# SyncE's large transfers placed around the landing of the rows of maxima, and the router's matmuls in two column groups

### Which function is being tuned?

```python
x = x + xattn(layernorm(x), ctx, ctx, mask, wq, bq, wk, bk, wv, bv, wo, bo)
x = x + ffn(layernorm(x), Wg, W1, W2, W3)

# xattn: 16 heads of 32
scores = einsum('bhqd,bhkd->bhqk', qh, kh) / sqrt(32); scores = where(mask == 0, -1e9, scores)
out = einsum('bhqk,bhkd->bhqd', softmax(scores), vh) @ wo.T + bo

# ffn: 8 experts, capacity = tokens / 8
scores = (x_flat @ Wg.T).T
top_vals, token_idx = top_k(scores, capacity); token_w = softmax(top_vals)
xg = x_flat[token_idx]
h = silu(einsum('eic,ehc->eih', xg, W1)) * einsum('eic,ehc->eih', xg, W3)
y = einsum('eih,ech->eic', h, W2) * token_w[..., None]
out = zeros_like(x_flat).at[token_idx].add(y)
```

### Which lines change?

The router's scores of 256 tokens, which were one accumulation over 256 columns, become two of 128 columns each, in two column groups of TensorE (output partitions 0 and 32), copied by two instructions and stored by two transfers. On SyncE's queue the load of x for the batch after next is issued in unit 5 instead of unit 0; the residual is loaded in the next batch's unit 0 instead of unit 7, with its bias added on GpSimd in units 1 and 2; the spills of k move by one unit; and in units 0, 2 and 6 SyncE waits (`rows_landed`) until the next unit's rows of maxima have landed before it issues the context, residual and mask loads and the stores of the router's scores and the normed tokens.

```diff
--- before.py
+++ after.py
@@ -92,8 +92,9 @@
         bo_row = sb("bo_row", [P, D])
         ident = sb("ident", [P, P])
         mx = sb("mx", [P, QT, HG])
-        rows3 = sb("rows3", [64 + E, QW], F32R)
-        mx_hi, mx_lo, rscore = rows3[0:HG, :], rows3[32:32 + HG, :], rows3[64:64 + E, :]
+        rows3 = sb("rows3", [96 + E, QW], F32R)
+        mx_hi, mx_lo = rows3[0:HG, :], rows3[32:32 + HG, :]
+        rscore = [rows3[64 + 32 * i:64 + 32 * i + E, 0:P] for i in range(2)]
         wg = sb("wg", [P, CT, E])
         ones = sb("ones", [P, DK])
         b_q, b_k, b_v = (sb(f"b_{n}", [P, NG]) for n in "qkv")
@@ -228,7 +229,7 @@
                 "v": lambda: (v_done, of_values(b, t)),
                 "o": lambda: (x2_done, KT * (b - 1) + t + 1),
                 "rt": lambda: (xnT_done, KT * (b - 1) + t + 1),
-                "rs": lambda: (rscore_done, RS * (b - 1) + t + 1),
+                "rs": lambda: (rscore_done, 2 * (RS * (b - 1) + t + 1)),
                 "lt": lambda: (xT_lo_done, KT * (b + 1) + t + 1),
             }[kind]()
 
@@ -319,8 +320,10 @@
                 sp.dma_start(xn_dram[bass.ds(b, 1)].rearrange("o (t p) d -> p (o t) d", p=P), tok2[:, :, :]).then_inc(xn2_out, 16)
 
             def store_router(b, t):
-                sp.wait_ge(rscore_done, RS * b + t + 1)
-                sp.dma_start(router_dram[bass.ds(b, 1), :, t * QW:(t + 1) * QW].rearrange("o e p -> e (o p)"), rscore.bitcast(F32)).then_inc(rscore_out, 16)
+                for i in range(2):
+                    sp.wait_ge(rscore_done, 2 * (RS * b + t) + i + 1)
+                    s = slice(t * QW + i * P, t * QW + (i + 1) * P)
+                    sp.dma_start(router_dram[bass.ds(b, 1), :, s].rearrange("o e p -> e (o p)"), rscore[i].bitcast(F32)).then_inc(rscore_out, 16)
 
             load_x(0)
             load_ctx(0, 0)
@@ -346,56 +349,68 @@
                 spill_k(t, t)
                 spill_q(t, t)
 
+            def rows_landed(unit):
+
+                sp.wait_ge(mx_rows, MX_ROWS * (unit + 2))
+
             def body(b, first, last):
                 for u in range(UNITS):
                     unit = UNITS * b + u
-                    if u in (5, 6, 7) and not last:
-                        spill_k(NG * (b + 1) + u - 5, u - 5)
                     if u % 2 == 0 and not (last and u == 6):
                         stack(NG * b + u // 2 + 1, (u // 2 + 1) % NG)
                     if u == 0:
                         stack_row(b, 1)
+                        if first:
+                            sp.wait_ge(xT_lo_done, KT)
+                            load_x(1)
+                        rows_landed(unit)
                         if not last:
 
-
-                            sp.wait_ge(xT_lo_done, KT * (b + 1))
-                            load_x(b + 1)
                             load_ctx(b + 1, 0)
                             load_ctx(b + 1, 1)
+                        if not first:
+                            load_residual(b - 1)
+                    if u == 1:
+                        spill_k(NG * b + 3, 3)
                     if u == 2:
+                        spill_q(NG * b + 3, 3)
+                        rows_landed(unit)
                         if not last:
                             for t in range(2, CT):
                                 sp.wait_ge(ctx_lo_done, CT * (b + 1) + t - 1)
                                 load_ctx(b + 1, t)
-                        spill_k(NG * b + 3, 3)
-                        spill_q(NG * b + 3, 3)
+                            load_keep(b + 1)
                     if u == 3 and not first:
                         store_x2(b - 1, 0)
                         store_x2(b - 1, 1)
                     if u == 4 and not first:
                         store_x2(b - 1, 2)
                         store_x2(b - 1, 3)
+                    if u == 5 and b + 2 < B:
+
+                        sp.wait_ge(xT_lo_done, KT * (b + 2))
+                        load_x(b + 2)
                     if u in (5, 6, 7) and not last:
                         spill_q(NG * (b + 1) + u - 5, u - 5)
+                    if u in (4, 5, 6) and not last:
+                        spill_k(NG * (b + 1) + u - 4, u - 4)
                     if u == 6:
                         if not last:
                             stack_row(b + 1, 0)
+                        rows_landed(unit)
+                        if not first:
+                            store_router(b - 1, 0)
+                            store_xn(b - 1)
                     if u == 7:
                         if not first:
+                            store_router(b - 1, 1)
+                            sp.wait_ge(rscore_out, 32 * RS * b)
+                            sp.sem_inc(rscore_seen, 1)
 
                             sp.wait_ge(xn2_out, 16 * b)
                             sp.wait_ge(xnT_done, KT * b)
-                        load_residual(b)
-                        if not first:
-                            store_router(b - 1, 1)
-                    if u == 2 and not last:
-                        load_keep(b + 1)
-                    if u == 6 and not first:
-                        store_xn(b - 1)
-                        store_router(b - 1, 0)
-                    if u == 7 and not first:
-                        sp.wait_ge(rscore_out, 16 * RS * b)
-                        sp.sem_inc(rscore_seen, 1)
+                        if last:
+                            load_residual(b)
 
             over_batches(sp, B, body)
 
@@ -408,7 +423,7 @@
             sp.wait_ge(x2_out[0], 32 * B)
             sp.wait_ge(x2_out[1], 32 * B)
             sp.wait_ge(xn2_out, 16 * B)
-            sp.wait_ge(rscore_out, 16 * RS * B)
+            sp.wait_ge(rscore_out, 32 * RS * B)
 
         @block.tensor
         def _(pe):
@@ -447,9 +462,11 @@
                 if kind == "rs":
 
                     pe.wait_ge(xnT_done, KT * (b - 1) + 2 * t + 2)
+
                     for c in range(CT):
-                        last = nc.tensor.matmul(bank[0:E, 0:2 * P].rearrange("e (t p) -> e t p", t=2), wg[:, c, :],
-                                                ctx_f[:, :, c * P:(c + 1) * P], start=(c == 0), stop=(c == CT - 1))
+                        for i in range(2):
+                            last = nc.tensor.matmul(bank[32 * i:32 * i + E, 0:P], wg[:, c, :], ctx_f[:, i, c * P:(c + 1) * P],
+                                                    start=(c == 0), stop=(c == CT - 1), tile_position=(0, 32 * i))
                 else:
                     if kind == "lt":
                         src = tok
@@ -819,8 +836,9 @@
                 elif kind == "rs":
                     dve.wait_ge(job_done, done)
                     if t > 0:
-                        dve.wait_ge(rscore_out, 16 * (RS * (b - 1) + t))
-                    nc.vector.tensor_copy(rscore.bitcast(F32), bank[0:E, 0:2 * P]).then_inc(rscore_done, 1)
+                        dve.wait_ge(rscore_out, 32 * (RS * (b - 1) + t))
+                    for i in range(2):
+                        nc.vector.tensor_copy(rscore[i].bitcast(F32), bank[32 * i:32 * i + E, 0:P]).then_inc(rscore_done, 1)
                 elif kind == "lt":
                     dve.wait_ge(xT_hi_done, KT * (b + 1) + t + 1)
                     s = slice(t * P, (t + 1) * P)
@@ -1024,9 +1042,6 @@
                     for w in OUTPUTS[u]:
                         if not (first and w < 0):
                             output_lo(UNITS * b + w, w % UNITS)
-                    if u == 0 and not first:
-                        for t in range(1, KT):
-                            residual_bias(b - 1, t)
                     if u == 1 and not last:
                         inverse_sigma(0, mv1, KT * (b + 2), rstd1, 4 * (b + 1))
                     if u == 4 and not first:
@@ -1036,13 +1051,20 @@
                         ctx_rest(b + 1, 2)
                         ctx_rest(b + 1, 3)
                     add_up(unit, 0)
+                    if u == 2 and not first:
+                        residual_bias(b - 1, 1)
+                        residual_bias(b - 1, 2)
                     if "a" in table[u] and table[u]["a"][0] == "k":
                         k_rest(group(b, table[u]["a"][1]))
                     if u == 1 and not last:
                         ctx_rest(b + 1, 0)
                         ctx_rest(b + 1, 1)
                     add_up(unit, 1)
-                    if u == UNITS - 1:
+                    if u == 1 and not first:
+                        residual_bias(b - 1, 0)
+                    if u == 2 and not first:
+                        residual_bias(b - 1, 3)
+                    if last and u == UNITS - 1:
                         residual_bias(b, 0)
 
             over_batches(pool, B, body)
```

### Where does the old version spend its time?

One profiled execution on the slowest core, in us unless ns is written; L12 is line 12 of the kernel. 1 busy time (PEld: TensorE's weight loads), 2 busy tenths in 40 slices (PEclk: granted clock), 3 DMA queues, 4 the chain that ended last, 5 costly groups with the idle time before them and its releaser, 6 DMA issues. The chain is left out here.

```text
span 3034.1 us, 46903 instructions
## 1 busy us (share of the span) xinstructions
PE 2838.9 (94%) x17729; PEld 2179.3 (72%) x17729; DVE 1801.2 (59%) x2786; ACT 1300.7 (43%) x2202; POOL 1517.7 (50%) x1004
## 2 busy tenths in 40 slices
PE   5999999999999999999999972699999999999998
PEld 3677777777777777777777741588888888788887
DVE  4776776777677677677677747635343443535331
ACT  2555655565555565556555531222222232222221
POOL 2787777787777778678778652111111111111111
PEclk9999999999999999999999985799999999999999
DMA  5455555546545555454554422123323231323321
GB/s 174 113 151 158 151 144 149 157 137 172 152 117 159 161 143 148 138 172 137 161 146 129 134 83 92 56 56 84 89 61 90 65 97 41 111 54 84 79 42 19
DMA packets 147303, 348.98 MB, mean 115 GB/s; under 512 B 16240, under 2 KB 17520, under 8 KB 140976
## 3 DMA queue, kind: packets, MB, share of 16 engines
q1 hardware_dynamic: 130736, 311.93, 35.2%
q0 software_dynamic: 14336, 33.56, 6.2%
q10 hardware_dynamic: 2048, 1.05, 0.1%
HBM read 227.33 MB, written 117.70 MB: 114 GB/s over the span
## 5 line engine op out<-in xcount | busy, mean ns | idle before, releaser
L659 ACT ACTIVATE probs<-ps_exp 128x512 f32<-128x512 f32 x1024 | 611.2, 599 | 473.9 <-PE ps_exp L490 458.8
L843 DVE TENSOR_REDUCE mx<-ps_max 128x1 f32<-128x512 f32 x1024 | 671.3, 685 | 184.2 <-PE ps_max L480 179.3
L990 POOL TENSOR_TENSOR psumk<-psumk,probs 128x1024 f32<-128x1024 f32 x256 | 612.4, 2392 | 27.9 <-ACT probs L659 1.8
L1688 POOL DMA_INDIRECT out<-y,idx_out x64 | 102.8, 1606 | 920.7 <-DVE y L1584 672.4
L990 POOL TENSOR_TENSOR psumk<-probs 128x1024 f32<-128x1024 f32 x128 | 304.3, 2377 | 368.0 <-PE ps_av L518 341.6
L490 PEld LDWEIGHTS ps_exp<-qs,ks 100*128 100x128 f32 x2048 | 368.6, 191 | 156.2 <-DMA qs<-rows 52.8
L490 PE MATMUL ps_exp<-qs,ks 100*128 100x256 f32 x2048 | 436.4, 296 | 34.5 <-DMA qs<-rows 32.4
L480 PE MATMUL ps_max<-ks,qs 98*128 98x512 f32 x1024 | 401.6, 413 | 15.2 <-DVE mx L843 11.2
L1442 PE MATMUL ps_h<-exT_hi,ew_hi 128*128 128x512 f32 x1024 | 401.9, 392 | 1.5 <-DVE exT_lo L1560 1.5
L1442 PE MATMUL ps_h<-exT_lo,ew_hi 128*128 128x512 f32 x1024 | 399.4, 390 | 0.0
L1442 PE MATMUL ps_h<-exT_hi,ew_lo 128*128 128x512 f32 x1024 | 399.0, 390 | 0.0
(11 more groups left out here) (206 smaller groups left out, 4947.7 us busy)
## 6 DMA issues: line engine op xcount, KB each, us to landing
qs<-q_parts SPq DMA_DIRECT2D x192, 256.0 KB, 4.5
ks<-k_parts SPq DMA_DIRECT2D x192, 256.0 KB, 6.6
w_stage<-in_weights SPq DMA_DIRECT2D x48, 1024.0 KB, 5.0
tok<-in_x SPq DMA_DIRECT2D x32, 1024.0 KB, 7.1
k_parts<-k_st SPq DMA_DIRECT2D x64, 512.0 KB, 2.9
q_parts<-q_st SPq DMA_DIRECT2D x64, 512.0 KB, 6.3
ctx_f<-in_ctx SPq DMA_DIRECT2D x64, 256.0 KB, 7.7
out<-tok SPq DMA_DIRECT2D x64, 256.0 KB, 4.1
```

Of the source, the lines that this page charges most:

```text
L659: nc.scalar.activation(probs[:, kt, h, :], ps_exp[:, h, :], ACT.Exp, scale=SCALE).then_inc(exp_done, 1)
L843: nc.vector.tensor_reduce(out=mx[:, qt, pair:pair + 1], in_=ps_max[:, qt, :], axis=AX_X, op=ALU.max).then_inc(max_done, 1)
L990: nc.gpsimd.tensor_tensor(out=psumk[:, :, :], in0=probs[:, 0] if step == 0 else psumk[:, :, :], in1=probs[:, step + 1], op=ALU.add).then_i ...
L1688: pool.indirect_dma_start(out=out, out_offset=bass.IndirectOffsetOnAxis(ap=idx_out[:, i:i + 1], axis=0), in_=y[:, i % HTT, :], in_offset=N ...
```

### How long did it take before?

| | |
|---|---|
| time, median of 3 runs | 3033.56 us (3032.57 to 3034.28) |
| time of the profiled execution | 3036.09 us |
| span of the profiled execution | 3034.1 us, mean granted clock 0.971 |
| busy over the span | PE 2838.9, PEld 2179.3, DVE 1801.2, ACT 1300.7, POOL 1517.7 us |
| 110 to 1640 us (attention) | PE 1487.61, DVE 1105.60, ACT 889.13, POOL 1171.49 us of 1530; clock 1.00; DMA share 0.52 |
| 1740 to 3034 us (experts) | PE 1178.24, DVE 569.76, ACT 314.25, POOL 235.11 us of 1294; clock 0.94; DMA share 0.28 |

### Faster or slower?

The kernel now needs 1.7% more time.

| | before | after |
|---|---|---|
| median time | 3033.07 us | 3083.45 us (3082.02 to 3086.94) |
| ratio, 95% interval | | 1.0169 [1.0151, 1.0187] |
| span of the profiled execution | 3034.1 us | 3080.3 us |
| 110 to 1640 us: PE busy, granted clock | 1487.61 us, 1.00 | 1447.87 us, 0.97 |
| 110 to 1640 us: DVE, ACT, POOL busy | 1105.60, 889.13, 1171.49 us | 1071.34, 859.30, 1128.13 us |

The account below looks back on a forecast made before the run. The prediction took TensorE to be the limit while attention runs, and subtracted 25 us of waits and 18 us of router matmuls from 3033.6 us, giving about 2991 us, between 2968 and 3020.

Parts of the forecast that it names:

- full granted clock: Attention, about 110 to 1640 us: TensorE is the limit, busy 1487.6 of those 1530 us at full granted clock.
- waits on the rows of maxima: TensorE in attention: 31.3 us idle in 42 waits, three units per batch; moving and holding transfers gains 25 us.
- The step that failed: Attention: time comes off only where TensorE stands still or its own work gets shorter; the change touches both.
- most spills to stay where they were: SyncE's queue: the stack loads and most spills stay, while x's load moves to unit 5; no size given.
- two gains: Whole kernel: 25 us from TensorE's waits and 18 us from the router matmuls, taken off 3033.6 us.
- The router's column groups: Router matmuls on TensorE: two groups of 128 columns halve a 1.9 us job, about 29 us over 32; 18 taken.
- The way to the slower side: Units 2, 3, 5: late context loads, ScalarE standing, x load delaying rows; 64 us lost, about 3054 us; slower 0.08.

### Why was the prediction wrong?

The forecast was 2991 us, 43 us less than before; measured were 3083.45 us, 1.7% more than before.

**The main cause of the outcome.** In unit 6 the change puts the third spill of k ahead of the copies of the next batch's mask rows on SyncE's queue. The spill waits until GpSimd has made the residue of k (what is left of it when its rounded part is taken off), at the end of the unit; the copies, whose source had been ready for 10 us (written by 1266.40, issued at 1277.15), wait behind it; and TensorE, whose first score matmul of the next batch needs them, stands still. In the changed kernel:

```profile
PE ps_max L497 <- DMA ks<-ks: 66.0, 15, 4.7
```

over the span, 15 times 4.4 us. The kernel before had it once, for 1.2 us. With the copies issued ahead of the spill and nothing else altered the kernel took 2982.55 us, ratio to the kernel before 0.9844 [0.9828, 0.9861], and this wait fell to 1.0 us. With that order alone put into the kernel before, it took 3118.28 us in the one run made, 87 us more than before, and the wait was 66.2 us. So the order is both needed and enough; in the changed kernel it costs about 99 us.

**Of these 99 us, 65 are standing still and most of the rest is the clock.** Behind the stall that was read closely TensorE ran for 5.3 us at 0.52 of its full speed, 2.5 us lost; over the 10 us behind each of the 15 stalls the granted clock comes to 37.8 us lost in all, where 99 - 65 leaves 34. Each fall came within a stall of over 4 us or less than 1 us behind it. This is what the Trainium skill describes (TensorE: Matmul & The Clock Gate, HAM oscillation — how this bites in real kernels): a wait for a DMA inside a loop lets the engine fall to the lower clock, and the next stretch of matmuls begins there, every time round. The trace agrees, at 0.52 for 5.3 us after a stall of 4.4 us.

**The kernel before paid for the clock too, a little.** The prediction took attention to run at full granted clock, and the mean is 1.00 when rounded. But behind the four longest of its 42 waits on the rows of maxima, 1.53, 1.63, 1.67 and 1.71 us, the clock fell to 1.2 GHz for about 3.4 us, some 1.7 us lost each time and 7 us in all; behind the others, of up to 1.36 us, it did not fall. One of the four in the kernel before, where TensorE waited 1.53 us until 1274.97 and was busy for 1.47 of the 3 us shown first (columns: us, busy time of PE, PEld, DVE, ACT and POOL with the number of instructions, granted clock, DMA share, GB/s):

```profile
1272.00:1275.00 3.00, 1.47 (x9) 0.89 (x7) 2.35 (x6) 1.65 (x3) 2.86 (x2) 1.00 0.61 216
1275.00:1276.10 1.10, 1.10 (x6) 0.97 (x7) 1.10 (x3) 0.51 (x1) 1.10 (x1) 1.00 0.00 0
1276.10:1279.60 3.50, 3.50 (x12) 2.91 (x11) 1.77 (x4) 1.43 (x4) 3.18 (x3) 0.51 0.00 0
1279.60:1282.00 2.40, 2.40 (x13) 2.02 (x13) 2.21 (x8) 0.79 (x2) 0.31 (x2) 1.00 0.00 0
```

**The step that failed.** The prediction said that time comes off only where TensorE stands still or where its own work gets shorter, took most spills to stay where they were, and added up two gains. In the diff all four spills of k move. It had no term for what the new order of the queue makes late. It read the moves in the diff for the bytes that they take out of the way, and not for the semaphore that each issue waits for and for what stands behind it. The third spill of k went from unit 7 to unit 6, 512 KB, which in bytes is nothing much; what counts is that its wait ends at the end of unit 6, and that 12 KB with a deadline at that very moment came to stand behind it. This could have been read before. Of the waits of SyncE in the kernel before, 110 to 1640 us, those for GpSimd's residue of k are the second in sum:

```profile
SPq L295 <- POOL k_st L973: 400.0, 42, 11.5
```

And that kernel issued that very spill at 1246.37, a microsecond behind the first score matmul of the next batch at 1245.39, while its row copies had gone out at 1236.17, ahead of both.

**The waits on the rows of maxima** were read as 31.3 us in the stretch from 110 to 1640 us, and 25 us of gain were expected from moving and holding the transfers together. (Scaled up to 16 batches, 31.3 x 16/14 is 35.8 us and not the 33 of the prediction; over the whole span the trace has 32.4 us.) That these waits would go held: in the changed kernel 0.2 us of them are left in that stretch. What it brought was less: against the kernel before with the column groups alone (3002.28 us) the moves and the holding together, with the row copies in order, are worth 19.7 us. With the row copies in order, the kernel took 2982.55 us with the holding and 3006.86 us without it: 24.3 us for the holding. The moved transfers took off a part of the wait themselves (31.3 to 22.1 us in the stretch), but the kernel without holding is 4.6 us slower than the one before with the column groups alone, so the moved transfers by themselves brought nothing. It has a new wait, of TensorE on GpSimd's sums, 8.6 us in 14 waits in attention, which is about as much as was gained on the rows. The trace points at the first of the bias additions that the change put into units 1 and 2 of the next batch. In the kernel with the row copies first, it stands directly ahead of the sum that TensorE waits for:

```profile
1042.63 1.31 POOL L995 TENSOR_TENSOR tok<-tok,bo_row 128x512 f32<-128x512 f32 x1
1043.89 2.39 POOL L1008 TENSOR_TENSOR psumk<-psumk,probs 128x1024 f32<-128x1024 f32 x1
...
1046.33 0.64 PE L535 MATMUL ps_av<-psumk,ones 128*32 128x256 f32 x8 [0.58 <-POOL psumk L1008]
```

No kernel was measured with this addition elsewhere, so that it makes the wait is argued and not shown.

**The router's column groups** were put at 29 us by halving a job and then cut to 18, since short pieces with their weight loads were not expected to overlap fully. The mechanism was right and the cut was wrong: the groups alone brought 29.3 us (3002.28 against 3031.62 us, 0.9906 [0.9889, 0.9922]), and a job fell from 1.9 to 1.04 us, a factor of 1.8. By their busy time the 32 jobs make 27 us of that; the waits on the rows of maxima were 3.0 us shorter in that kernel and none was longer than 1.4 us, so a few of the 29.3 us may be theirs. The Trainium skill (TensorE: Matmul & The Clock Gate, Why this matters for your kernels) gives 2.38 times for three column tiles of 32 output rows with 512 columns; two tiles of 8 output rows with 128 columns gave 1.8 times here, somewhat under the number of tiles in both.

**The way to the slower side** that the prediction named had the right sign and the wrong place: the held context loads would come some 8 us after the rows and keep ScalarE, and the load of x in unit 5 would make another unit's rows late, for 3054 us. Neither happened. Held, the context loads of the changed kernel land 2.9 us after issue (median), where it had been 7.7 us in the kernel before, and 6.1 us in the kernel with the transfers in the new places and nothing held:

```profile
ctx_f<-in_ctx SPq DMA_DIRECT2D x64, 256.0 KB, 2.9
```

And with the row copies in order TensorE waited 0.6 us for rows and 0.3 us for ScalarE's exponentials in the whole of attention.

**The steps one by one.** From 3031.62 us: 29.3 less for the groups, 4.6 more for the moves without the holds, 24.3 less for the holds, 2982.55 us; and 101 more for the order, by the medians of 3083.45 and 2982.55 us (99 by the ratios to the kernel before, which took 3033.07 us beside the one and 3031.62 us beside the other). These are differences between kernels measured one after the other, so they add up by themselves; the check on them is in the traces. The order's 101 us stand beside 65 us of waiting and 37.8 us of clock, and the holding's 24.3 us beside the 23.5 us of waits on the rows over the whole span that the kernel without it has. Without the order the gains would have been 49 us where 43 had been forecast. That these are so near is in part luck: the groups brought 11 us more than was put down for them, and the moves and the holding 5 us less.

### What carries over to other kernels?

A queue's program order is a list of waits, not of bytes. When transfers are moved on it, write down for each what it waits for and when that is true, and then look at what stands behind it: a small copy with a deadline must never stand behind a spill whose source is made at the end of the same stage. A gain in one term and a new stall can hide each other in one number, so after a change that moves many things look first for a waiter that wasn't in the list before.

### What was not expected of the hardware?

A stall of TensorE of 4.4 us cost about 6.6 us by the rates of this case (99 us over 15 stalls), the last 2.2 us or so through the lower clock after it. And far shorter waits can cost it too: in the kernel before, the four longest waits on the rows of maxima, 1.53 to 1.71 us, each had about 3.4 us at 1.2 GHz behind them, so each cost twice its own length.
